# Scores of an attention: one full-precision product per head against split products of two heads side by side

### What does this kernel compute?

```python
B, S1, S2, DCA = (2, 512, 256, 16)
QDIM, KDIM, H = (512, 256, 16)
HD = QDIM // H
SCALE = HD ** (-0.5)
...
def _attn(q, k, v):
    s = jnp.einsum('bhqd,bhkd->bhqk', q, k) * SCALE
    p = jax.nn.softmax(s, axis=-1)
    return jnp.einsum('bhqk,bhkd->bhqd', p, v)
...
q = _ln((x @ Wq + bq).reshape(b, s1, H, HD), qn_w, qn_b)
kv = jnp.concatenate([y_main @ Wk + bk, y_main @ Wv + bv], axis=-1)
kv = kv.reshape(b, s2, H, 2 * HD)
k = _ln(kv[..., :HD], kn_w, kn_b)
v = kv[..., HD:]
qT = q.transpose(0, 2, 1, 3)
ctx = _attn(qT, k.transpose(0, 2, 1, 3), v.transpose(0, 2, 1, 3))
...
ctx = ctx + DCA_WEIGHT * ctx_dca
return ctx @ Wo + bo
```

### What does the change do?

The queries and keys of the first attention are each kept as a high part (rounded to the reduced type FP32R) and a low part (what is left), without mask. A head's scores are three products, high by high, high by low and low by high, over its own 32 rows and 360 columns (one column of padding). Two heads are issued together, their products alternating between two row groups and writing to two banks. There are four banks for scores throughout. The weight and bias of the keys move from ScalarE to VectorE, GpSimd splits the keys, VectorE splits the queries, and the masking of the queries goes away. The chunks of the second sequence are transposed one head earlier, the second half of the small attention's mixing two heads later, and the first output uses another bank. (Parts of the diff that only rename, or that follow a tile to its new bank, are left out.)

```diff
@@ -178,12 +178,17 @@
         kd_own = wd_flat[:, 1536:2048].rearrange("p (g j k) -> p g j k", j=G, k=ND)
         vd_own = sb("vd_own", [P, NG, G * HD0])
         xn, xnT = sb("xn", [S, D]), sb("xnT", [P, DT, S])
-        raw, cen, sq = sb("raw", [S, D]), sb("cen", [P, KT + 1, D]), sb("sq", [P, 2, D])
+        cen, sq = sb("cen", [P, KT + 1, D]), sb("sq", [P, 2, D])
         raw_d = sb("raw_d", [DR, D])
         nmean, msq, rstd = sb("nmean", [P, KT + 1, H]), sb("msq", [P, KT + 1, H]), sb("rstd", [P, KT + 1, H])
         row_mean, mean_d, msq_d, rstd_d = sb("row_mean", [ROW + 1, H])[ROW:ROW + 1, :], sb("mean_d", [DR, H]), sb("msq_d", [DR, H]), sb("rstd_d", [DR, H])
         kn, qn = sb("kn", [KR, KT, D]), sb("qn", [S, D])
-        keysT, qT = sb("keysT", [P, NG, NM]), sb("qT", [P, H, S])
+        NK = NM + 1
+        keysT_hi = sb("keysT_hi", [P, NG, NK])
+        with nc.sbuf_tensor("a0_keys_staged", [P, NG, NK], FP32) as keys_staged:
+            pass
+        keysT = keysT_hi, sb("keysT_lo", [P, NG, NK])
+        qT = sb("qT_hi", [P, NG, S]), sb("qT_lo", [P, NG, S])
         vals = sb("vals", [KR, B, KT, D])
         probs, probsT_flat = sb("probs", [S, 4, KV]), sb("probsT", [KR, 2 * KT * G * S])
         probsT = probsT_flat[:, :].rearrange("p (i t g s) -> p i t g s", i=2, t=KT, g=G)
...
@@ -230,7 +235,7 @@
         unit_rows = [KR, KR, KR, S]
         bias_products = (1, sbank[1], S), (2, obank, DR), (0, sbank[0], P)
         KEYS, TOKENS, QUERIES, VALUES = ((4, 5, 6), (12, 13, 14)), (7, 15), (8, 17), ((9, 10, 11), (16, 18, 19))
-        CHUNKS_T, QUERIES_T = ((1, 2, 3, 4), (7, 8, 9, 10)), (5, 6)
+        CHUNKS_T, QUERIES_T = ((1, 2, 3, 4), (6, 8, 9, 10)), (5, 7)
 
         def nth(k, b):
 
@@ -244,7 +249,7 @@
 
             if n < TO_PROJ:
                 return (sbank + [wbank, tbank])[n % 4]
-            return ([proj[0]] + sbank)[(n - TO_PROJ) % 3]
+            return (proj[0], wbank if n > TO_PROJ + 1 else proj[1], *sbank)[(n - TO_PROJ) % 4]
 
         def pt_bank(n):
             return proj[1] if n >= H and n % 2 else ptbank
@@ -330,19 +335,21 @@
                 pool.wait_ge(normed, LAST_ROOT)
                 pool.tensor_tensor(by_head(raw_d[:, :]), by_head(raw_d[:, :]), rstd_d[:, :].unsqueeze(2).broadcast_to([DR, H, HD0]), ALU.mult).then_inc(normed, 1)
 
-            def queries(c, b):
-
-                pool.wait_ge(q_affine, Q_AFFINE[b])
-                if b:
-                    pool.wait_ge(scores, (b - 1) * H + G * c + G)
-                pool.tensor_tensor(qT[:, G * c:G * c + G, :], q_all[:, b, c, :].unsqueeze(1).broadcast_to([P, G, S]),
-                                   head_rows[:, :].unsqueeze(2).broadcast_to([P, G, S]), ALU.mult).then_inc(q_ready, 1)
+            def split_keys(c, b):
+
+                i = b * NG + c
+                pool.wait_ge(keys_affine, i + 1)
+                pool.tensor_copy(keysT[0][:, c, 0:NM].bitcast(FP32R), keys_staged[:, c, 0:NM]).then_inc(keys_ready, 1)
+                pool.wait_ge(keys_ready, 2 * i + 1)
+                pool.tensor_tensor(keysT[1][:, c, 0:NM].bitcast(FP32R), keys_staged[:, c, 0:NM], keysT[0][:, c, 0:NM], ALU.subtract).then_inc(keys_ready, 1)
 
             tnorm.root_of(pool, 0)
-            for k in range(KT + 1):
+            for k in range(KT):
                 normalise(k, 0)
+            split_keys(0, 0)
+            normalise(KT, 0)
             for c in range(1, NG):
-                queries(c, 0)
+                split_keys(c, 0)
 
             for b in range(B):
                 for h in range(H):
@@ -356,8 +363,8 @@
                         pool.tensor_tensor(x_all[:, b, :], x_all[:, b, :], bo[:, :], ALU.add).then_inc(x_biased, 1)
                     if not ahead and h == 0:
                         normalise_last_keys()
-                    if ahead and h >= 12:
-                        queries(h - 12, b + 1)
+                    if ahead and 11 <= h < 11 + NG:
+                        split_keys(h - 11, b + 1)
 
             for n, ((rows, hi, lo), arrived, g) in enumerate(((pre.wk, pre.wk_in, 0), (pre.wq, pre.wq_in, 0), (pre.wk, pre.wk_in, 1), (pre.wq, pre.wq_in, 1))):
                 pool.wait_ge(arrived[g], 16)
@@ -397,11 +404,6 @@
 
                 act.wait_ge(msqs, k + 1)
                 act.activation(rstd[0:unit_rows[k], k, :], msq[0:unit_rows[k], k, :], ACT.Sqrt).then_inc(rooted, 1)
-
-            def chunk(c, b):
-
-                act.wait_ge(trs, CHUNKS_T[b][c])
-                act.activation(keysT[:, c, :], chunk_bank(c, b)[:, 0:NM], ACT.Identity, bias=kb, scale=kw).then_inc(keys_ready, 1)
 
             def exp(n):
 
@@ -433,13 +435,9 @@
             root(2)
             take_values(0, 0)
             square(KT, 0)
-            chunk(0, 0)
-            chunk(1, 0)
             root(KT)
             act.activation(sums[:, 31:32], ident[0:S, 0:1], ACT.Exp, scale=0.0)
             take_values(1, 0)
-            for c in range(2, NG):
-                chunk(c, 0)
             take_values(2, 0)
             exp(0)
 
@@ -461,12 +459,10 @@
                         if h == 5:
                             act.wait_ge(d_by_dve, D_CENTRED)
                             act.activation(sq_d[:, :], raw_d[:, :], ACT.Square, scale=HD0 ** -0.5).then_inc(d_by_act, 1)
-                        if h >= 12:
-                            chunk(h - 12, b + 1)
                     else:
                         if h == 3:
                             act.wait_ge(d_by_pe, D_KEYS_T)
-                            act.activation(kdT[:, :, :], wbank[:, 0:NG * DR].rearrange("p (g s) -> p g s", s=ND), ACT.Identity,
+                            act.activation(kdT[:, :, :], tbank[:, 0:NG * DR].rearrange("p (g s) -> p g s", s=ND), ACT.Identity,
                                            bias=db, scale=dw).then_inc(d_by_act, 1)
                         if h == 7:
                             act.wait_ge(d_by_dve, D_SHIFTED)
@@ -524,20 +520,37 @@
                     dve.tensor_tensor(cen[0:rows, k, :], proj[k % 2][0:rows, :], bk[0:rows, :], ALU.add).then_inc(proj_out[k % 2], 1)
                     return
                 dve.wait_ge(units, QUERIES[b])
-                dve.tensor_tensor(raw[:, :], proj[1][0:S, :], bq[0:S, :], ALU.add).then_inc(proj_out[1], 1)
-                dve.wait_ge(proj_out[1], proj_use(b, 3))
-                link(dve.tensor_reduce(nmean[0:S, KT, :], by_head(raw[:, :]), AXX, ALU.add))
-                link(dve.tensor_scalar(nmean[0:S, KT, :], nmean[0:S, KT, :], -1.0 / HD0, None, ALU.mult))
                 if b:
                     dve.wait_ge(normed, nth(KT, b - 1))
-                dve.tensor_tensor(by_head(cen[0:S, KT, :]), by_head(raw[:, :]), nmean[0:S, KT, :].unsqueeze(2).broadcast_to([S, H, HD0]),
+                dve.tensor_tensor(cen[0:S, KT, :], proj[1][0:S, :], bq[0:S, :], ALU.add).then_inc(proj_out[1], 1)
+                dve.wait_ge(proj_out[1], proj_use(b, 3))
+                link(dve.tensor_reduce(nmean[0:S, KT, :], by_head(cen[0:S, KT, :]), AXX, ALU.add))
+                link(dve.tensor_scalar(nmean[0:S, KT, :], nmean[0:S, KT, :], -1.0 / HD0, None, ALU.mult))
+                dve.tensor_tensor(by_head(cen[0:S, KT, :]), by_head(cen[0:S, KT, :]), nmean[0:S, KT, :].unsqueeze(2).broadcast_to([S, H, HD0]),
                                   ALU.add).then_inc(q_cen, 1)
 
             def queries_out(b):
 
                 dve.wait_ge(trs, QUERIES_T[b])
                 dve.tensor_scalar(q_all[:, b, :, :], queries_bank(b)[:, 0:NG * S].rearrange("p (g s) -> p g s", g=NG), qw, qb,
-                                  ALU.mult, ALU.add).then_inc(q_affine, 1)
+                                  ALU.mult, ALU.add).then_inc(q_ready, 1)
+                if b:
+                    dve.wait_ge(scores, b * H)
+                dve.wait_ge(q_ready, Q_AFFINE[b])
+                dve.tensor_copy(qT[0][:, :, :].bitcast(FP32R), q_all[:, b, :, :]).then_inc(q_ready, 1)
+                dve.wait_ge(q_ready, Q_HI[b])
+                dve.tensor_tensor(qT[1][:, :, :].bitcast(FP32R), q_all[:, b, :, :], qT[0][:, :, :], ALU.subtract).then_inc(q_ready, 1)
+
+            def keys_out(c, b):
+
+                dve.wait_ge(trs, CHUNKS_T[b][c])
+                dve.tensor_scalar(keys_staged[:, c, 0:NM], chunk_bank(c, b)[:, 0:NM], kw, kb, ALU.mult, ALU.add).then_inc(keys_affine, 1)
+
+            def pad_keys():
+
+                dve.wait_ge(set_up, 3)
+                for part in keysT:
+                    dve.tensor_scalar(part[:, :, NM:NK].bitcast(FP32R), ident[:, 0:1].unsqueeze(1).broadcast_to([P, NG, 1]), 0.0, None, ALU.mult)
 
             def max_(n):
 
...
@@ -660,13 +673,13 @@
             invert(1)
             invert(2)
             unit(KT, 0)
+            keys_out(0, 0)
+            keys_out(1, 0)
             variances(KT, 0)
             invert(KT)
+            for c in range(2, NG):
+                keys_out(c, 0)
             queries_out(0)
-            dve.wait_ge(q_affine, 1)
-            dve.wait_ge(set_up, MADE + 6 + G)
```

(98 more changed lines are left out.)

### What did one profiled run look like?

How to read it: one execution, slowest core, us unless ns; L and a number is a source line. 1 busy time by engine, 2 the same in 40 slices (tenths; PEclk the granted TensorE clock), 3 DMA queues, 4 the chain that set the end, 5 groups by cost and what they waited for, 6 DMA issues and landing times. The chain is left out here.

```text
span 368.4 us, 6300 instructions; the slowest of 8 cores (365.6 to 368.4 us)
## 1 busy us (share of the span) xinstructions
PE 351.8 (95%) x2233; PEld 277.8 (75%) x2233; DVE 235.1 (64%) x528; ACT 196.0 (53%) x639; POOL 135.0 (37%) x170
## 2 busy tenths in 40 slices
PE   8999999999999998989999999999899999999996
PEld 3635555677577777878888878888778889999974
DVE  5475656467357876659776696659567266997600
ACT  2146456857336847758566665468246253675400
POOL 2035395999235453215455373313102022500000
PEclk9999999999999999999999999999999999999999
DMA  7999930000000008300810030101139835000000
GB/s 148 325 247 281 211 79 2 3 0 2 2 1 3 0 2 202 140 2 16 271 58 2 0 114 2 58 0 44 73 74 294 306 122 187 2 0 3 2 25 25
DMA packets 16773, 30.62 MB, mean 83 GB/s; under 512 B 4531, under 2 KB 5171, under 8 KB 16742
## 3 DMA queue, kind: packets, MB, share of 16 engines
q1 hardware_dynamic: 16308, 30.04, 27.8%
q10 hardware_dynamic: 434, 0.18, 0.3%
HBM read 29.75 MB, written 0.46 MB: 82 GB/s over the span
## 5 line engine op out<-in xcount | busy, mean ns | idle before, releaser
L1153 POOL TENSOR_TENSOR a_msq<-a_msq,a_eps 125x4 f32<-125x4 f32 (+1 forms) x32 | 12.0, 376 | 80.6 <-ACT a_squares L1194 80.5
L1155 POOL TENSOR_TENSOR a_root<-a_msq,neg_half 125x4 f32<-125x4 f32 (+1 forms) x32 | 34.7, 1083 | 2.5
L1194 ACT ACTIVATE a_squares<-a_proj 125x128 bf16<-125x128 f32 (+1 forms) x112 | 29.5, 288 | 9.1 <-PE a_proj L1576 9.1
L1393 DVE TENSOR_TENSOR a_probsT_lo<-a_pt,a_probsT_hi 125x336 fp32r<-125x336 f32 x30 | 15.0, 500 | 18.8 <-ACT a_probsT_hi L1225 18.7
L1225 ACT ACTIVATE a_probsT_hi<-a_pt 125x336 fp32r<-125x336 f32 x30 | 14.1, 470 | 23.1 <-PE a_m L1576 20.3
L1362 DVE TENSOR_TENSOR a_kn<-a_proj,a_root 125x512 f32<-125x512 f32 (+1 forms) x28 | 19.3, 688 | 8.7 <-POOL a_root L1155 8.4
L1194 ACT ACTIVATION_READ_ACCUMULATOR a_squares<-a_proj 125x1 f32 (+1 forms) x112 | 24.4, 220 | 0.0
L1216 ACT ACTIVATE a_probs<-a_s,a_nmax 112x375 f32<-112x375 f32 x30 | 17.7, 589 | 5.6 <-DVE a_nmax L1381 5.6
L1209 ACT ACTIVATE a_keysT_hi<-a_t 128x500 fp32r<-128x500 f32 x21 | 12.9, 614 | 12.4 <-PE a_t L1606 12.4
L1606 PE MATMUL a_t<-ident,a_kn 125*128 125x125 f32 (+1 forms) x116 | 17.2, 270 | 2.3 <-DVE a_keysT_lo L1375 2.1
L1576 PE MATMUL a_proj<-pre_kq_wk_hi,a_ctxT_hi 128*125 128x512 f32 x44 | 19.4, 442 | 0.0
(11 more groups left out here) (492 smaller groups left out, 1137.6 us busy)
## 6 DMA issues: line engine op xcount, KB each, us to landing
pre_wq_loaded<-in_L_xattn_Wq SPq DMA_DIRECT2D x4, 1024.0 KB, 13.8
a_wo_loaded<-in_L_xattn_Wo SPq DMA_DIRECT2D x4, 1024.0 KB, 7.6
pre_late_w_gate_loaded<-in_L_ffn_W_gate SPq DMA_DIRECT2D x1, 2752.0 KB, 15.6
pre_late_w_up_loaded<-in_L_ffn_W_up SPq DMA_DIRECT2D x1, 2752.0 KB, 22.6
f_w_down_loaded<-in_L_ffn_W_down SPq DMA_DIRECT2D x1, 2560.0 KB, 11.2
pre_wk_loaded<-in_L_xattn_Wk SPq DMA_DIRECT2D x4, 512.0 KB, 10.7
a_wv<-in_L_xattn_Wv SPq DMA_DIRECT2D x4, 512.0 KB, 5.2
a_wq<-in_L_xattn_Wq SPq DMA_DIRECT2D x1, 1024.0 KB, 11.0
```

The costliest lines, as they stand in the source:

```text
L1155: pool.tensor_tensor(root[0:rows, m % 4, :], msq[0:rows, m % 4, :], neg_half[0:rows, :].broadcast_to([rows, G]), ALU.pow).then_inc(roots, 1)
L1194: ins = act.activation(squares[0:rows, m % 4, cols], unit_bank(m)[0:rows, cols], ACT.Square, scale=SCALE, accum_out=msq[0:rows, m % 4, j:j ...
L1393: dve.tensor_tensor(probsT[1][:, :, n % G, :].bitcast(FP32R), pt_bank(n)[0:KR, 0:KT * S].rearrange("p (t s) -> p t s", t=KT), probsT[0][:, ...
```

### What were the times without the change?

| | |
|---|---|
| median of 3 runs | 370.37 us (369.73 to 388.24) |
| profiled execution | 370.13 us, span of the slowest core 368.4 us |
| granted TensorE clock, all cores | 0.997 to 1.0 of full speed |
| TensorE busy in the span | 351.8 us (95%) |
| first attention's scores start | 32.28 us into the span |
| exponential of a head (ScalarE L411) | 563 ns, and 203 ns to read its sum |
| copy of a head's transposed probabilities (ScalarE L419) | 450 ns |
| keys of a group with weight and bias (ScalarE L404) | 653 ns |
| last GpSimd work of the first attention ends | 94.35 us; its next begins at 105.45 us |

### What was predicted before the run?

TensorE was taken to bound the first attention (busy 65.79 of 67.20 us). Pairs save 11.5 us; ScalarE's pace returns about 2, the turn about 1, the start about 1.1: net about 7 off, 363.4 us, range 359.5 to 367.6.

### What happened to the run time?

The kernel now needs 4.8% more time.

The changed kernel took 387.76 us in the profiled execution and 384.93 and 390.66 us in two others; a fourth, of 396.81 us, had two cores of one die well behind all the rest and is left out, as such executions are on both sides throughout. Its time over that of the kernel before is 1.048, 95% interval 1.029 to 1.066. It is slower by about 18 us, where 7 us less were forecast.

The account below looks back on a forecast made before the run.

Parts of the forecast that it names:

- Products in different row groups overlap: First attention's scores: split products in different row halves run together on TensorE, as 64-row ones starting 0.01 us apart already do.
- A pair of heads in 0.48 us, 11.5 us off in all: First attention's scores on TensorE: an overlapping split pair takes about 0.48 us instead of 1.20, 11.5 us less over 16 pairs.
- 1.1 us at the start and 1 us at the turn for the new staging: First score waits about 1.1 us for key copies, split and query operations; TensorE waits about 1 us more between sequences.
- ScalarE sets the pace of dense stretches, 2 us back: Second sequence: a head asks ScalarE for about 1.0 us, TensorE about 0.75, so about 2 us of the gain is lost.
- The way to the slower side: Pairs do not overlap, gaining only 3.7 us, while key steps hold up both starts of scores by 3 us each: 372.5 us.

### Why was the prediction wrong?

**The main cause, not forecast at all: the clock of TensorE.** Every term was taken at full clock. In the changed kernel TensorE fell to 1.2 GHz (granted 0.50) on all eight cores at the turn between the two sequences. On six of them it fell at 69 to 73 us and stayed there to the outputs of the attention, at 107 to 110 us. On the other two it fell at 64 us and came back for some microseconds before it fell again. The mean clock was 0.942 to 0.964 against 0.997 to 1.0. What makes the difference between the kernels is the height of the score products. With the split products over 128 rows the kernel took 374.5 us at a clock of 0.998 to 1.0. With as many products, of as many columns, over 32 rows it took 401.1 us at 0.919 to 0.939. A full-precision product of 128 rows (the identity by itself) added for each head, the 32-row scores left as they are, kept the clock full (377.4 us); the same added over 32 rows did not (404.2 us, one execution). A kernel with all of the change but the split products kept it too (376.3 us). How long TensorE was without work does not order the runs: with the 32-row products one after the other it was busy 10.75 of the 12 us from 60 to 72 us and the clock fell at 73.6 us, with the 128-row ones 9.67 of the same 12 us, and there was no fall. Nor is the height enough by itself: in the first sequence the same 32-row products stood between projections over 128 rows and 512 columns, and on seven of eight cores the clock stayed full there. It fell at the turn, where transposes, 32-row products and mixing are nearly all there is.

The Trainium skill, in "TensorE: Matmul & The Clock Gate", Part 1, says that the throttled state is the default and that activity of the engine releases it; the table in its section "Why this matters for your kernels" warns of long gaps without matmuls. The trace agrees that there is a throttled state, at half the clock. It doesn't show the fall as one of long gaps: on core 4 the longest wait around it was 0.9 us, and at half clock the engine was busy 25.99 of 26 us without getting the full one back. Here the measurement decides.

What the fall costs, by an estimate: on core 4, the kernels with 32 and with 128 rows one after the other have spans of 390.7 and 368.9 us, and 2 x (1 - 0.939) x 390.7 = 47.7 us at half clock lie between them, so 0.46 us per us. The changed kernel has 2 x (1 - 0.951) x 382.8 = 37.5 us at half clock on that core, 17 us by that rate, of the 18 us by which it is slower. What would be left at full clock is best counted from the transposes of the first queries, as they start at 28.96 us on that core in the changed kernel and at 27.05 us before: 353.8 us from there to the end, 337 us without the 17, against 338.6 us before. So by this estimate, which takes a microsecond at half clock to cost the same in both kernels, the change would have brought about 2 us at full clock, and not 7. The kernel with the added 128-row products, all at full clock, is compatible with it: 343.8 us from there on, with about 8.8 us of added products in it, an unknown part of them in time in which TensorE waits.

**Products in different row groups overlap: right.** Their starts are 0.01 us apart. The Trainium skill says in the same page, Part 3, that products on distinct row groups run at the same time; the trace agrees. It also agrees with the table in "Why this matters for your kernels", by which a product of 32 rows alone takes as long as one of 128: 0.16 to 0.17 us from start to start for both.

**A pair of heads in 0.48 us, 11.5 us off in all: mis-sized.** A pair takes 0.69 us of the stream at full clock, since the first products to the second are 0.26 us and the last to the transposes 0.26 us, where the sum had 0.16 us for each. That is 0.51 us less than before per pair, 8.2 us in all. (The forecast's terms add up to 7.4 us off, which it took as 7.)

**1.1 us at the start and 1 us at the turn for the new staging: too little by a factor of almost three.** With full-precision scores of the old length, the restaged kernel took 376.3 us against 370.3 us, ratio 1.016 (1.014 to 1.019). 1.5 us are lost from the transposed queries to the first score (3.66 us for 2.14), 2.0 us at the turn between the sequences, from head 12 to head 16 (8.79 us for 6.76), 0.9 us from head 0 to head 12, and 1.3 us from head 16 to the next phase. The last two had no term in the sum, and what they consist of was not told apart.

**ScalarE sets the pace of dense stretches, 2 us back: not settled.** At half clock TensorE set it again, and no run measured this term alone. The kernels at full clock give no sign of it: from 80 to 106 us on core 4 TensorE was busy 24.3 to 25.4 us and ScalarE 10.3 to 14.1 us.

**The way to the slower side** was products that don't overlap and held-up starts, 372.5 us. The held-up starts were real, 3.5 us of the 6 us of the staging, but the overlapping products gave back more than all of it. What made the kernel slower by 18 us was neither of the two. It was the clock, which the forecast had neither as a term nor as a rival.

### What carries over to other kernels?

A product that uses a quarter of the array's rows took no less of the stream than a full one (0.16 to 0.17 us both), but did not keep TensorE's clock up here. Before replacing full-height products, look at what else the engine does in the same stretch: if it is mostly transposes and small products, the clock is at stake. At half clock the new pair (1.17 us) costs what the old one did (1.20 us), and what stands around it takes up to twice as long (3.62 us for 1.88 us of output products). Read the granted clock of each stretch first, ahead of any wait, and on every core, as the cores of one kernel can differ in it. And price the staging of a new operand form by a kernel that has all of the staging and the old product.

### What did the runs show of the hardware?

- Two kernels whose programs differ only in the rows of the score products (128 or 32) ran at a mean granted clock of 0.998 to 1.0 and of 0.919 to 0.939.
- On six of eight cores a full clock, once lost, did not come back in some 34 us of nearly unbroken work of transposes, 32-row products and mixing at 1.2 GHz; it came back in products of 128 rows and 512 columns. On the other two cores of the same execution it came back in between, behind transposes and a group's mixing (125 rows), and fell again 3 to 10 us later.
- With a full-precision 128 x 128 product added per head the clock stayed full, TensorE being busy 10.12 of the 12 us at the turn; with the same over 32 rows it fell, at 10.76 of 12 us.
